# A graph attention layer: another order of the first stage, three added products on TensorE, and GpSimd's last operations moved

**Profile.** One profiled execution on the slowest core, in us unless ns is written; L12 is line 12 of the kernel. 1 busy time (PEld: TensorE's weight loads), 2 busy tenths in 40 slices (PEclk: granted clock), 3 DMA queues, 4 the chain that ended last, 5 costly groups with the idle time before them and its releaser, 6 DMA issues.

```text
span 535.1 us, 9575 instructions
## 1 busy us (share of the span) xinstructions
PE 476.6 (89%) x3846; PEld 228.0 (43%) x3846; DVE 425.0 (79%) x633; ACT 389.7 (73%) x459; POOL 312.0 (58%) x153
## 2 busy tenths in 40 slices
PE   0698977999999999999999999999999979999995
PEld 0365632333333233323323333333234658888884
DVE  4868659988988998988988998998897796765252
ACT  4556868898898898898898897888997434446250
POOL 1000006997997998998998988999997160000000
PEclk9999998999999999999999999999999998999999
DMA  8987269042532683822742500060000101202021
GB/s 261 238 180 137 40 196 351 8 73 43 198 57 45 72 229 63 213 41 41 76 86 40 81 2 1 9 193 1 2 2 1 42 0 40 75 6 80 0 80 42
DMA packets 51051, 44.77 MB, mean 84 GB/s; under 512 B 35326, under 2 KB 45980, under 8 KB 50492
## 3 DMA queue, kind: packets, MB, share of 16 engines
q1 hardware_dynamic: 48496, 35.20, 25.3%
q0 software_dynamic: 2480, 8.92, 9.8%
q10 hardware_dynamic: 28, 0.01, 0.0%
HBM read 29.83 MB, written 14.81 MB: 83 GB/s over the span
## 4 chain that ended last, share of the span: by engine, by line
PE 61%; DVE 21%; ACT 12%; issue 4%; DMA 1%; ACTq 0%; DVEq 0%
PE slot L1287 15%; DVE probs L965 15%; PE acc L1302 10%; PE acc L1317 8%; ACT probs L689 6%; PE slot L1203 4%; ACT maskT L637 3%; PE acc L1399 3%; PE acc L1401 3%; PE acc L1400 3%; PE slot L1384 2%; PE slot L1386 2%; PE slot L1385 2%; PE slot L1346 2%; PE slot L1222 2%
## 5 line engine op out<-in xcount | busy, mean ns | idle before, releaser
L965 DVE SCALAR_TENSOR_TENSOR probs<-maskT,slot 128x1024 f32<-128x1024 bf16 x256 | 297.9, 1217 | 32.2 <-PE slot L1287 32.2
L689 ACT ACTIVATE probs<-probs 128x1024 f32<-128x1024 f32 x256 | 262.9, 1054 | 30.2 <-DVE probs L965 21.1
L512 POOL TENSOR_TENSOR added_up<-added_up,probs 128x1024 f32<-128x1024 f32 x96 | 228.0, 2396 | 14.6 <-ACT probs L689 14.2
L1302 PE MATMUL acc<-probs,V 128*32 128x512 f32 x1024 | 137.0, 607 | 2.0 <-ACT probs L689 0.8
L1317 PE MATMUL acc<-probs,ones 128*32 128x512 f32 x512 | 66.6, 592 | 0.0
L509 POOL TENSOR_TENSOR added_up<-probs 128x1024 f32<-128x1024 f32 x16 | 38.0, 2394 | 46.5 <-ACT probs L689 46.5
L1287 PE MATMUL slot<-q_hi,k_hi 32*128 32x512 f32 x384 | 48.7, 497 | 17.4 <-DVE probs L965 16.5
L1287 PEld LDWEIGHTS slot<-q_hi,k_hi 32*128 32x128 f32 x384 | 18.5, 182 | 100.9 <-DVE probs L965 97.9
L747 ACT ACTIVATE g_full<-slot 128x512 f32<-128x512 f32 x32 | 19.2, 600 | 50.4 <-issue 31.2
L1302 PEld LDWEIGHTS acc<-probs,V 128*32 128x32 f32 x1024 | 20.3, 108 | 50.4 <-ACT probs L689 27.9
L1287 PE MATMUL slot<-q_lo,k_hi 32*128 32x512 f32 x384 | 38.9, 393 | 0.0
(11 more groups left out here) (133 smaller groups left out, 559.1 us busy)
## 6 DMA issues: line engine op xcount, KB each, us to landing
adj_raw<-in_adj POOLq DMA_DIRECT2D x16, 512.0 KB, 5.0
xs<-in_x SPq DMA_DIRECT2D x4, 512.0 KB, 7.1
htn<-in_L_gnn_h_target SPq DMA_DIRECT2D x4, 512.0 KB, 7.4
ht_saved<-htn SPq DMA_DIRECT2D x1, 2048.0 KB, 6.8
k_hi_saved<-k_hi SPq DMA_DIRECT2D x1, 2048.0 KB, 8.6
k_lo_saved<-k_lo SPq DMA_DIRECT2D x1, 2048.0 KB, 12.4
v_saved<-V SPq DMA_DIRECT2D x1, 2048.0 KB, 9.4
inverse<-inverse_saved SPq DMA_DIRECT2D x8, 256.0 KB
```

The lines of the kernel that those rows point to most:

```text
L512: nc.gpsimd.tensor_tensor(added_up[:, pair], added_up[:, pair], at(i), ALU.add).then_inc(added, 1)
L689: nc.scalar.activation(p, p, ACT.Exp).then_inc(exped, 1)
L965: nc.vector.scalar_tensor_tensor(out=probs[:, u % RING], in0=m, scalar=MASKED if c else CEILING, in1=slot[u % SLOTS][:], op0=ALU.add, op1= ...
L1302: mm = pe.matmul(acc[HD * j:HD * j + HD, 0, :], V[:, i, h * HD:(h + 1) * HD], probs[:, (PAIRS * k + j // 2) % RING, j % 2, :], start=(i == 0),
```

**Starting point.**

| | before |
|---|---|
| time, median of 3 (lowest to highest) | 537.82 us (537.18 to 539.32) |
| the profiled execution: time, span | 536.88 us, 535.1 us |
| PE, DVE, ACT, POOL busy | 476.6, 425.0, 389.7, 312.0 us |
| first matmul of the scores (L1287) | 78.50 us |
| first mask operation of DVE (L965) | 79.99 us |
| start of the last piece of DVE's `result` (L1038) in the chain | 531.13 us |

**Computes.**

```python
h = jnp.maximum(_layernorm(x, axis=-1), 0.0)
# gnn(h_source=h, h_target, adj, nodemask):
hs = jnp.where(smask, layer_norm(h_source, ln1_scale, ln1_bias), 0.0)
ht = jnp.where(tmask, layer_norm(h_target, ln1_scale, ln1_bias), 0.0)
q = (ht @ Wq + bq).reshape(T, H, HD) / jnp.sqrt(jnp.float32(HD))
k = (hs @ Wk + bk).reshape(S, H, HD)
v = (hs @ Wv + bv).reshape(S, H, HD)
logits = jnp.einsum('thd,shd->hts', q, k)
logits = jnp.where(edge_mask[None] != 0, logits, NEG)
probs = jax.nn.softmax(logits, axis=-1)
ctx = jnp.einsum('hts,shd->thd', probs, v).reshape(T, D)
attn = jnp.where(tmask, ctx @ Wo + bo, 0.0)
ht = layer_norm(ht + attn, ln2_scale, ln2_bias)
ht = jnp.where(tmask, ht, 0.0)
out = x + ht + jax.nn.gelu(ht @ W1) @ W2
```

**Patch.**

- First stage: an activation with Sqrt stands first on ACT. The masked bias of the sources (`mask_beta`) goes from DVE to ACT, and DVE tests the row of nodes once, for all chunks. DVE's `centre(1)` stands ahead of the copy of the columns, and the steps of centring, scaling, splitting and evacuating stand in another order on DVE and ACT; the root and scale of the fourth chunk of targets stand earlier on both.
- PE makes three products of the identity with itself (128x512, f32) into an unused half of `acc` after the first transpose. Transposes of a chunk wait tile by tile, and products of the first group wait for their half of the contraction, not for all of it.
- Last stage: GpSimd's low part of W2 no longer waits for DVE's `yT_lo`; the two residual steps of chunk 3 wait for the end of `y_apply(0)` and for `yT_lo`. On PE the transposes of the first chunk come ahead of the last tile of `attend(2)`.
- SyncE reads the flag ahead of the last stores.

```diff
--- before.py
+++ after.py
@@ -26,6 +26,7 @@
...
 NEWTON = 3
+WARM = 3

...
...
@@ -441,9 +443,10 @@
...
                     sp.dma_start(xr[:], x_rows[:, rows_of(c + 1), :]).then_inc(x_again, 16)
-            sp.wait_ge(ht_kept, 16)
-            sp.wait_ge(q_kept, 16 * 4)
-            general = load_flag(sp, "sp")
+                if c == LAST - 1:
+                    sp.wait_ge(ht_kept, 16)
+                    sp.wait_ge(q_kept, 16 * 4)
+                    general = load_flag(sp, "sp")
             sp.wait_ge(stored, 32 * NCH)
...
@@ -553,11 +556,12 @@
...

-
-            pool.wait_ge(y_lo_out, DC)
             pool.wait_ge(w2_hi_made, 1)
             nc.gpsimd.tensor_tensor(w2_lo[:], w2_raw, w2_hi[:].bitcast(F32), ALU.subtract).then_inc(w2_lo_made, 1)
+
+            pool.wait_ge(norm_y, LN2)
             make_residual(LAST, 0)
+            pool.wait_ge(y_lo_out, DC)
             make_residual(LAST, 1)
...
@@ -636,35 +640,50 @@
...

+            def mask_beta(c):
+                if c == 0:
+                    act.wait_ge(columns_made, 1)
+                    act.wait_ge(row_tested, 1)
+                for d in range(DC):
+                    nc.scalar.activation(masked_beta[:, d, cols_of(c)], node_row[:, cols_of(c)], ACT.Identity,
+                                         scale=beta1[:, d:d + 1]).then_inc(beta_masked, 1)
+
+
+            act.wait_ge(made, 2)
+            nc.scalar.activation(warm[:], ones[:, 0:1], ACT.Sqrt).then_inc(warmed, 1)
             rectify(0)
...
             normalise_source(0)
+            mask_beta(0)
             source_root(1)
+            mask_beta(1)
             normalise_source(1)
-            act.wait_ge(columns_made, 1)
+            keys_hi(0)
+            rectify(2)
+            mask_beta(2)
             act.wait_ge(made, 3)
...
                                      ).then_inc(bv_spread, 1)
-            keys_hi(0, [0])
-            rectify(2)
-            keys_hi(0, [1])
-            rectify(3)
             values_out(0)
             source_root(2)
+            keys_hi(1, [0])
             normalise_source(2)
+            keys_hi(1, [1])
+            rectify(3)
+            mask_beta(3)
             act.wait_ge(wq_in, 16)
...
             nc.scalar.mul(qbias[:], qbias_raw, QSCALE).then_inc(q_scaled, 1)
-            keys_hi(1)
+            values_out(1)
             source_root(3)
-            values_out(1)
+            keys_hi(2, [0])
             normalise_source(3)
+            keys_hi(2, [1])
             target_root(0)
-            keys_hi(2)
+            values_out(2)
             normalise_target(0)
-            values_out(2)
             target_root(1)
...
@@ -673,13 +692,13 @@
...
             normalise_target(2)
+            target_root(3)
+            target_affine(2)
+            normalise_target(3)
             act.wait_ge(q_scaled, 2)
             queries_hi(0)
-            target_affine(2)
-            target_root(3)
-            normalise_target(3)
+            target_affine(3)
             queries_hi(1)
-            target_affine(3)
             queries_hi(2)
...
@@ -848,10 +867,9 @@
...

-            def mask_beta(c):
-                for d in range(DC):
-                    nc.vector.tensor_scalar(masked_beta[:, d, cols_of(c)], node_row[:, cols_of(c)], 1.0,
-                                            beta1[:, d:d + 1], ALU.is_equal, ALU.mult).then_inc(beta_masked, 1)
+            def test_nodes():
+                dve.wait_ge(node_row_in, 16)
+                nc.vector.tensor_scalar(node_row[:], node_row[:], 1.0, None, ALU.is_equal).then_inc(row_tested, 1)

...
@@ -891,52 +909,48 @@
...
             centre(0)
+            centre(1)
             dve.wait_ge(columns_turned, 1)
             nc.vector.tensor_copy(columns[:], acc[:, 0, 0:NV]).then_inc(columns_made, 1)
-            centre(1)
             dve.wait_ge(columns_made, 1)
...
             source_scale(0)
+            test_nodes()
             source_stats(1)
-            dve.wait_ge(node_row_in, 16)
-            mask_beta(0)
+            source_affine(0)
             source_scale(1)
-            source_affine(0)
             centre(2)
-            centre(3)
-            mask_beta(1)
+            source_affine(1)
             keys_lo(0)
-            source_affine(1)
             source_stats(2)
             source_scale(2)
-            mask_beta(2)
+            centre(3)
+            source_affine(2)
             keys_lo(1)
...
             source_scale(3)
-            source_affine(2)
-            mask_beta(3)
             target_stats(0)
+            source_affine(3)
+            keys_lo(2)
             target_scale(0)
             add_rest()
-            keys_lo(2)
-            source_affine(3)
             target_stats(1)
             target_scale(1)
+            keys_lo(3)
             test_mask(0)
-            keys_lo(3)
             target_stats(2)
             target_scale(2)
+            target_stats(3)
+            target_scale(3)
             test_mask(1)
...
             queries_lo(0)
-            target_stats(3)
-            target_scale(3)
+            queries_lo(1)
             test_mask(2)
-            queries_lo(1)
+            queries_lo(2)
             test_mask(3)
-            queries_lo(2)
             queries_lo(3)
...
@@ -1175,42 +1189,42 @@
...
         def _(pe):
-            def turn(dst, src, t0, signal):
+            def turn(dst, src, t0, signal, ready):
                 for t in range(TILES):
+                    pe.wait_ge(ready, t0 + t + 1)
                     for d in range(DC):
...
             def turn_source(c):
-                pe.wait_ge(normed_h, TILES * (c + 1))
                 if c:
                     pe.wait_ge(x_affine, DC * c)
-                turn(slot[0], xs, c * TILES, x_turned)
+                turn(slot[0], xs, c * TILES, x_turned, normed_h)

             def turn_target(c):
-                pe.wait_ge(normed_t, TILES * (c + 1))
                 if c == 0:
...
                     pe.wait_ge(t_affine, DC * c)
-                turn(acc if c == 0 else slot[0], htn, c * TILES, t_turned)
-
-            def project(dst, w, hT, signal):
+                turn(acc if c == 0 else slot[0], htn, c * TILES, t_turned, normed_t)
+
+            def project(dst, w, hT, signal, ready, c):
                 for g in range(GROUPS):
                     for d in range(DC):
+                        if g == 0:
+                            pe.wait_ge(ready, DC * c + d + 1)
                         mm = pe.matmul(dst[:, g, :], w[:, d, g * P:(g + 1) * P], hT[:, d, :],
...
             def keys(c):
-                pe.wait_ge(x_affine, DC * (c + 1))
                 if c == 0:
...
                     pe.wait_ge(k_lo_out, GROUPS * c)
-                project(slot[1], wk, hsT[c % 2], k_projected)
+                project(slot[1], wk, hsT[c % 2], k_projected, x_affine, c)

...
@@ -1224,7 +1238,6 @@
...
             def queries(c):
-                pe.wait_ge(t_affine, DC * (c + 1))
                 if c == 0:
...
@@ -1233,7 +1246,7 @@
...
                     pe.wait_ge(q_lo_out, GROUPS * (c - 1))
-                project(acc if c == 0 else slot[1 + c % 2], wq, hsT[c % 2], q_projected)
+                project(acc if c == 0 else slot[1 + c % 2], wq, hsT[c % 2], q_projected, t_affine, c)

...
@@ -1247,6 +1260,9 @@
...
             pe.transpose(acc[:, 0, 0:NV], vec_rows[:], ident[0:NV, 0:NV]).then_inc(columns_turned, 1)
+
+            for n in range(WARM):
+                pe.matmul(acc[:, 1, :], ident[:], ident[:, None, :].to_broadcast([P, TILES, P]), start=True, stop=True)
             turn_source(0)
...
@@ -1325,9 +1341,11 @@
...

-            def attend(c):
+            def attend(c, tiles=range(TILES)):
                 dst = ATTENDED[c][1]
-                if c == 0:
+                if tiles[0]:
+                    pass
+                elif c == 0:
                     pe.wait_ge(masked, PAIRS * NT - 2)
...
@@ -1340,12 +1358,13 @@
...
                     pe.wait_ge(last_divided, GROUPS)
-                for t in range(TILES):
+                for t in tiles:
                     at = c * CHUNK + t * P
...
                                        start=(d == 0), stop=(d == DC - 1))
-                mm.then_inc(attended, 1)
+                if t == TILES - 1:
+                    mm.then_inc(attended, 1)

...
@@ -1366,7 +1385,11 @@
...
                     pe.wait_ge(mixed, ATTENDED[LAST][0])
-                turn(slot[2], htn, c * TILES, y_turned)
+                for t in range(TILES):
+                    for d in range(DC):
+                        mm = pe.transpose(slot[2][:, d, t * P:(t + 1) * P], htn[:, c * TILES + t, d * P:(d + 1) * P],
+                                          ident[:])
+                mm.then_inc(y_turned, 1)

...
@@ -1410,8 +1433,9 @@
...

-            attend(2)
+            attend(2, [0, 1, 2])
             turn_y(0)
+            attend(2, [3])
             attend(1)
...
                 widen(c)
```

(1 more changed line is left out.)

**After the run.** The edit saved 3.2% of the run time.

| | before | after |
|---|---|---|
| time, median of 4 (lowest to highest) | 538.57 us (537.18 to 541.37) | 521.98 us (520.42 to 522.69) |
| profiled execution: time, span | 536.88, 535.1 us | 522.69, 521.0 us |
| start to DVE's first mask operation | 79.99 us | 71.11 us |
| from there to the end of DVE's last mask operation | 331.64 us | 332.74 us |
| from there to the end of the span | 123.47 us | 117.15 us |

The ratio of the times is 0.9682 (95% interval 0.9635 to 0.9728): faster. The lower three rows cut each span at the first row of DVE's mask operations (`probs<-maskT,slot`) and at the end of the last: 411.63 us before, 403.85 us after. The first stage gained 8.88 us, the attention stage lost 1.10 us, the last stage gained 6.32 us. Together that is 14.1 us, the whole difference of the spans.

A forecast was written before the change was run, and what follows sets the result against it. The first and last stages were held to be on the path that sets the end, with PE ending the first. Gains of 9 us and 5.5 us made 14.5 us, so 523.3 us, between 519 and 528.5 us.

The forecast's parts named there:

- The last stage: Last stage: DVE's operations of 2.20 and 2.24 us and PE's idle 3.84 us, then slower clock, go; 5.5 us gained.
- The loss that was feared there: Last stage: GpSimd's weight now overlaps DVE's residual of chunk 0, which may give back 1 to 2 us.
- The start of the first stage: First stage: table load, centring of chunk 1 and tile-by-tile transposes move the start about 3.5 us.
- The prediction's other side: PE waits for ACT, losing 6 us in first stage; GpSimd's weight eats last stage's gain: 541 us; slower given 0.02.
- The warming: First stage: three warming products fill PE's idle time ahead of its slow first work; some 3 us back.
- The later gaps: First stage: PE's gaps of 2.14 and 2.85 us partly close as a chunk's scales are ready earlier; about 3 us.
- The sum of the first stage: First stage: warming, earlier start and later gaps together given as 9 us.
- the half microsecond for the earlier transposes: Last stage: PE's earlier transposes return half a microsecond.
- Not forecast: the attention stage: Between 80 and 411 us DVE, ACT and PE pass scores round; nothing of that is touched.

**Why the prediction was right, and where its terms were off.**

The prediction said 523.3 us (519 to 528.5), as 9 us from the first stage and 5.5 us from the last. The kernel takes 521.98 us against 538.57. By the profiled executions the first stage, which ends with DVE's first mask operation, gave 8.88 us (79.99 to 71.11), the last 6.32 us, and the attention stage between them took 1.10 us back. The main cause is that PE stands idle less: 58.5 us of the span before, 41.5 us after. It stood idle in the first stage because its input came late, and in the last because short DVE operations were held by GpSimd's. Steps of the first were undone on the chip, singly or in groups, and GpSimd's order was changed alone. The moves of the masked bias, the waits for half of the contraction and the earlier read of the flag were not run alone.

**The last stage: right, and shown.** It was said that DVE's stretched operations (`g_lo`, the low part of gelu, 2.20 us, and a 128x4 operation 2.24 us) waited for GpSimd's operations, that PE's idle 3.84 us and a lower clock behind it came from this, and that 5.5 us would return. With GpSimd's three operations moved and nothing else the last stage became 5.51 us shorter and the kernel took 532.24 us against 537.87, ratio 0.9898. That is the 3.84 us and 1.67 us more; the prediction had put the clock at about 1.5 us. DVE's operations fell to 0.69 and 0.17 us, and the granted clock from 430 to 450 us read 1.00, where 430 to 460 us had read 0.94. The Trainium skill, page "SBUF — State Buffer", section "🔬 SBUF: two separate sides", calls the port pair that DVE and GpSimd share an exclusive lock, for a DVE operation in a two-port mode or with two inputs in SBUF: whichever starts first keeps it for its whole instruction, and the other is blocked. The trace agrees: two of the DVE operations that stood ended 0.03 us behind the end of a GpSimd operation (433.91 against 433.88, 436.39 against 436.36 us), and a 128x4 operation that began between two of GpSimd's took 0.17 us. `g_lo` ended 0.55 us behind GpSimd's weight, not with it.

**The loss that was feared there did not come.** GpSimd's weight now runs from 403.54 to 408.10 us, beside DVE's residual of chunk 0 (starting at 406.13 us). That operation took 1.23 us, as before, and the statistics behind it 1.41 us, as before. The residual reads one operand from PSUM and one from SBUF; `g_lo` reads two from SBUF. The 1 to 2 us feared there were zero.

**The start of the first stage: right in size.** Moving the table load, centring chunk 1 earlier and following tile by tile were to bring the start forward by 3.5 us. PE's first transposes moved from 17.08 to 13.54 us. With these three steps alone undone they stood at 16.86 us. Two readings in it were off. The table load was not moved: of two loads the second, at 12.15 us, is no longer made, since behind the load for Sqrt at 3.27 us both the rectified rows and the root run without another. And DVE's first affine (the scale and bias of the first normalisation) now waits 0.71 us for the masked bias that ACT took over; the keys regain most of it, as they start behind one half of the affine. The first keys gained 3.35 us (20.55 to 17.20). The prediction's other side, that PE would wait for ACT chunk by chunk and lose 6 us, did not come: this wait is what the start shows of it, and the stage gained 8.88 us.

**The warming: wrong, by a factor of four.** It was said that three products ahead of the first transposes would give about 3 us. Without them the first mask operation comes only 0.79 us later (71.90 us). The step that failed is the one from "PE is fast before its first transposes" to "PE is fast in its first keys" (the projection of the first chunk). The products did their work (their first piece took 1.22 us, their last 0.59), and the keys' first two pieces ran at 0.64 to 0.67 us; but PE then stood 0.89 us ahead of the transposes and 1.74 us behind them, and from 18 us on the granted clock fell to its lower level (0.50 of 2.4 GHz, so 1.2 GHz) for about 3.4 us. The keys took 5.37 us, against 5.99 before the change. With one more product ahead of the transposes and two behind them the clock stayed at 1.00, the keys took 3.67 us and the first mask operation came at 69.29 us. That is 2.61 us earlier than without any warming: the 3 us were near what a clock that stays up is worth. The Trainium skill, page "TensorE: Matmul & The Clock Gate", section "🔬 Part 1: The HAM clock gate (the "warmup" mystery)", says that the throttled state is the default and that activity releases it. The runs agree by the durations of the same product, 1.22 us at the start and 0.59 us later.

**The later gaps: right in kind, too small in size.** The prediction gave them 3 us. PE's first keys end 3.97 us earlier than before (22.57 against 26.54 us), the stage 8.88 us earlier, so 4.9 us came behind the first keys. Three steps carry that. One affine on DVE placed behind the statistics of the next chunk again costs 2.47 us and brings back a gap of 2.34 us on PE. The fourth chunk of targets put back late on both engines costs 2.06 us. And the waits tile by tile, which the prediction counted only for the start, work at later chunks too: with whole-chunk waits and the old start the stage ended 4.96 us later, of which only 2.85 us were there when the first keys ended, and 1.4 us of the rest came at the third and fourth chunk of sources. These costs overlap and don't add up to 8.88 us.

**The sum of the first stage, 9 us against 8.88, was right by luck, because errors cancelled**: 2.2 us too much for the warming, 1.9 us too little for the later gaps. Besides, its terms of 3, 3.5 and 3 us add up to 9.5 us, not to 9. In the last stage the half microsecond for the earlier transposes was named and not added: the stage gave 6.32 us where 5.5 were summed.

**Not forecast: the attention stage.** It was held to be untouched, and its program is, but it took 332.74 us against 331.64. The difference is there within the first 14 us: DVE's eleventh mask operation begins 12.97 us behind the first before and 14.04 us after. At the start of this stage PE waits for the other engines, and its clock falls to 0.50 for a while, about 3.4 us long before and 6.8 us after, so that the mean from 60 to 100 us is 0.96 and 0.91; from 100 to 395 us it is 1.00 in both. In the changed kernel and its variants with a mean of 0.91 this stage takes 332.6 to 332.8 us, in the kernel before and in the one with GpSimd's part alone (0.96) 331.6 to 331.7 us, and with the gaps filled, where the clock did not fall at all, 330.66 us. What sets how long the clock stays down there stays open; each is one profiled execution, and nothing was run on it alone. It is not the same in each execution: the four of the changed kernel read mean clocks of 0.989 (the profiled one) to 0.996 over the span, with spans of 521.0 to 518.6 us.

The first mask operations of DVE, before, after, and with the gaps filled:

```profile
79.99 4.73 DVE L965 SCALAR_TENSOR_TENSOR probs<-maskT,slot 128x1024 f32<-128x1024 bf16 x4
```

```profile
71.11 2.34 DVE L979 SCALAR_TENSOR_TENSOR probs<-maskT,slot 128x1024 f32<-128x1024 bf16 x2
```

```profile
69.29 11.62 DVE L979 SCALAR_TENSOR_TENSOR probs<-maskT,slot 128x1024 f32<-128x1024 bf16 x10
```

Four and two mask operations run without a break where the clock falls, ten where it does not.

**What to carry to other kernels.**

Where a tiny operation of DVE takes over 2 us in a profile, look for the GpSimd operation that ends at the same moment, and move that one into a stretch in which DVE reads PSUM or waits; here this was worth 5.5 us of 538. Where PE is to be the engine that sets the time, look at each of its gaps for the step that ends it, and ask whether the step has to stand where it does in its own engine's order: one affine, and the root, scale and statistics of one chunk, each moved by a few places, were worth about 2 us each. Warming products paid 0.8 us here with gaps behind them, and with those gaps filled too 2.6 us: check the granted clock in the stretch where the real work begins, not where the products are.

**What was not expected of the hardware.**

- Gaps of 0.89 and 1.74 us, with 1.92 us of short transposes between them, were followed by a fall of the granted clock to 0.50 at 18 us. In the profile of a kernel with the same start there was no gap ahead of the transposes, only the 1.74 us behind them, and it fell at 17 us. Three other gaps of 2.14, 2.34 and 2.85 us, in the midst of steady work, were followed by no fall (the products behind them took 3.70, 3.67 and, for eight transposes, 1.09 us).
- The granted clock of the kernel before reads 1.00 from 20.6 to 25 us, while the first five pieces of its first keys take 1057 to 1220 ns against 592 ns later. The slow first work of PE does not show in that column; it has to be read from the durations.
- In the attention stage, a clock at 0.50 for 6.8 us, for 3.4 us or not at all (means of 0.91, 0.96 and 1.00 over 40 us) goes with 332.7, 331.7 and 330.7 us.
- A 128x4 operation of DVE that takes 0.17 us alone took 2.36 us beside a GpSimd operation, and GpSimd's operation that began during DVE's `g_lo` took 2.85 us against 2.36 us.
